# Holding each row gather until the gather two before it has landed

## The diff under test

Before it issues gather n, GpSimd also waits until gather n-2 has landed. So that a count stands for one gather alone, each row buffer gets two semaphores, one for the gathers with an even running number and one for those with an odd number; whoever reads a whole tile waits for both. The wait is left out for the first two gathers and for the last three, whose second-last goes to `end_rows`. Sizes, order of work and the pacing by half tiles stay as they are.

```diff
--- before.py
+++ after.py
@@ -111,9 +111,16 @@
     SPLIT = GF[LAST] - 5
     END_PARTS = [range(SPLIT, GF[LAST] - 2), range(GF[LAST] - 2, GF[LAST] - 1), range(GF[LAST] - 1, GF[LAST])]
 
-    def gathered_until(t):
-
-        return 16 * sum(GF[u] for u in range(t % RING, t + 1, RING))
+    def gathered_until(t, q):
+
+        return 16 * sum((sum(GF[:u]) + g) % 2 == q for u in range(t % RING, t + 1, RING)
+                        for g in range(SPLIT if u == LAST else GF[u]))
+
+    def landed_by(n):
+
+        t = max(u for u in range(TILES) if sum(GF[:u]) <= n)
+        return t % RING, 16 * sum((sum(GF[:u]) + g) % 2 == n % 2 for u in range(t % RING, t + 1, RING)
+                                  for g in range(GF[u]) if sum(GF[:u]) + g <= n)
 
     def codes_until(j):
 
@@ -276,7 +283,7 @@
         picks_squared = sem("picks_squared")
         picks_reduced = sem("picks_reduced")
         last_squared = sem("last_squared")
-        gathered = [sem(f"gathered{k}") for k in range(RING)]
+        gathered = [[sem(f"gathered{k}_{q}") for q in range(2)] for k in range(RING)]
         gathered_end = [sem(f"gathered_end{k}") for k in range(3)]
         end_squared = sem("end_squared")
         squared = sem("squared")
@@ -366,8 +373,13 @@
                     if begun_until(n) > 0:
                         pool.wait_ge(half_tile_begun, begun_until(n))
                         pool.nop(nofuse=True)
+                    if n >= 2 and not (t == LAST and g >= SPLIT + 2):
+
+                        slot, count = landed_by(n - 2)
+                        pool.wait_ge(gathered[slot][n % 2], count)
+                        pool.nop(nofuse=True)
                     at = t * F + F - GF[t] + g
-                    to, landed = rows[t % RING][:, g * W:(g + 1) * W], gathered[t % RING]
+                    to, landed = rows[t % RING][:, g * W:(g + 1) * W], gathered[t % RING][n % 2]
                     if t == LAST and g >= SPLIT:
                         to, landed = end_rows[:, g - SPLIT, BOTH], gathered_end[max(0, g - END_PARTS[0][-1])]
                     pool.indirect_dma_start(
@@ -556,7 +568,8 @@
                                         .rearrange("p (f e) -> p e f", e=E), AX.X, ALU.add).then_inc(reduced, 1)
 
             def sum_tile(t):
-                dve.wait_ge(gathered[t % RING], gathered_until(t))
+                for q in range(2):
+                    dve.wait_ge(gathered[t % RING][q], gathered_until(t, q))
                 sum_rows(t, t, 0, GF[t], picks[:, t, SUMMED, :], pick_sq[:, t, SUMMED, :])
 
             def make_x(m):
@@ -672,14 +685,16 @@
             sum_pick_squares(BLOCKS - 1, 2, TB, SUMMED, BLOCKS + 1)
             make_x(PAIR_G)
             pick(NJ - 2, 0)
-            dve.wait_ge(gathered[B0 % RING], gathered_until(B0))
+            for q in range(2):
+                dve.wait_ge(gathered[B0 % RING][q], gathered_until(B0, q))
             sum_rows(B0, B0, 0, GF[B0], sums[:, 0, BOTH], sums[:, 0, SQ])
             pick(NJ - 2, 1)
             add_lin(PAIR_G)
             make_x(A_G)
             pick_last(0)
             make_x(E_G)
-            dve.wait_ge(gathered[LAST % RING], gathered_until(LAST) - 16 * (GF[LAST] - SPLIT))
+            for q in range(2):
+                dve.wait_ge(gathered[LAST % RING][q], gathered_until(LAST, q))
             sum_rows(LAST, LAST, 0, SPLIT, sums[:, 1, BOTH], sums[:, 1, SQ])
             pick_last(1)
             add_lin(A_G)
@@ -754,7 +769,8 @@
                     ACT.Square).then_inc(squared, 1)
 
             def square_tile(t):
-                act.wait_ge(gathered[t % RING], gathered_until(t))
+                for q in range(2):
+                    act.wait_ge(gathered[t % RING][q], gathered_until(t, q))
                 square_rows(t, t, 0, GF[t])
 
             def square_sums(m):
@@ -864,7 +880,8 @@
             square_last(TB, TB + 1)
             relu1(A_G, 1)
             square_sums(E_G)
-            act.wait_ge(gathered[LAST % RING], gathered_until(LAST) - 16 * (GF[LAST] - SPLIT))
+            for q in range(2):
+                act.wait_ge(gathered[LAST % RING][q], gathered_until(LAST, q))
             square_rows(LAST, LAST, 0, SPLIT)
             relu2(A_G)
             relu1(E_G, 0)
```

## The program it belongs to

```python
sp_emb = emb_tables[fidx, sp_input]            # 2048 x 26 x 32
lin_vals = lin_tables[fidx, sp_input, 0]       # 2048 x 26
lin_output = ds_input @ lin_w.T + lin_b + jnp.sum(lin_vals, axis=1, keepdims=True)
s = jnp.sum(sp_emb, axis=1)
bi_pooled = 0.5 * (s * s - jnp.sum(sp_emb * sp_emb, axis=1))
x = jnp.concatenate([bi_pooled, ds_input], axis=1)
h = jax.nn.relu(x @ w1.T + b1)                 # 256 wide
h = jax.nn.relu(h @ w2.T + b2)                 # 128 wide
out = jax.nn.sigmoid(h @ fw.T + fb + lin_output)
```

## Baseline

| what | before |
|---|---|
| time, median of 3 runs | 462.09 us (459.86 to 464.19) |
| profiled execution, its own time | 460.8 us |
| span of its records | 459.0 us |
| TensorE busy | 413.0 us, 90% |
| VectorE busy | 332.2 us, 72% |
| ScalarE busy | 258.3 us, 56% |
| GpSimd busy | 283.3 us, 62% |
| mean granted TensorE clock | 0.944 |

### One profiled run, no edit

The page is one execution under the profiler, slowest core; times in us unless marked ns, Lnnn a source line. Parts: engine busy times, 40 slices in busy tenths (PEclk is TensorE's granted clock), DMA queues, the critical chain, the costliest instruction groups (busy, mean ns, idle before and its releaser), DMA issues.

```text
span 459.0 us, 5552 instructions
## 1 busy us (share of the span) xinstructions
PE 413.0 (90%) x1798; PEld 339.8 (74%) x1798; DVE 332.2 (72%) x358; ACT 258.3 (56%) x450; POOL 283.3 (62%) x309
## 2 busy tenths in 40 slices
PE   8899899799999899899897989979979798699897
PEld 5688778688788778778686877868868685468564
DVE  8769959676876883794887659647949598397544
ACT  6699946446286366276467616736527396261224
POOL 5667657557557657557565755756647557457560
PEclk9999999799899899899999999989989799799799
DMA  7612151111412115111152113411105111011110
GB/s 209 191 30 28 23 166 26 22 22 15 155 33 27 22 12 173 19 24 25 11 174 28 15 22 64 129 10 25 23 9 176 12 11 13 9 12 14 12 14 0
DMA packets 17126, 23.03 MB, mean 50 GB/s; under 512 B 6246, under 2 KB 16184, under 8 KB 16187
## 3 DMA queue, kind: packets, MB, share of 16 engines
q1 hardware_dynamic: 7560, 17.62, 12.0%
q0 software_dynamic: 9536, 5.05, 11.2%
HBM read 22.61 MB, written 0.04 MB: 49 GB/s over the span
## 4 chain that ended last, share of the span: by engine, by line
PE 60%; DVE 12%; issue 11%; another core or an unknown queue 9%; ACT 5%; DMA 1%; SPq 0%; DVEq 0%; ACTq 0%
PE cand L899 28%; PE cand L902 28%; DVE masked L492 3%; DVE gates L467 3%; DVE low L479 1%; ACT distance L718 1%; ACT gates L726 1%; DVE picks L552 1%; DVE pick_sq L555 1%; DMA stage<-tabs 1%; DVE pick_sums L533 1%; DVE pick_sums L547 1%; ACT high L693 1%; PE cand L946 1%
## 5 line engine op out<-in xcount | busy, mean ns | idle before, releaser
L373 POOL DMA_INDIRECT rows<-table,row_idx x293 | 277.4, 947 | 160.7 <-issue 78.6
L899 PE MATMUL cand<-high,gates 128*128 128x462 f32 x826 | 322.5, 390 | 18.1 <-issue 15.5
L902 PE MATMUL cand<-low,gates 128*128 128x462 f32 x826 | 319.3, 387 | 13.8 <-issue 13.7
L899 PEld LDWEIGHTS cand<-high,gates 128*128 128x128 f32 x826 | 162.9, 197 | 54.3 <-issue 33.3
L902 PEld LDWEIGHTS cand<-low,gates 128*128 128x128 f32 x826 | 162.7, 197 | 38.0 <-issue 19.4
L492 DVE TENSOR_TENSOR masked<-cand,mask 128x924 f32<-128x924 f32 x58 | 64.8, 1117 | 89.1 <-remote 83.0
L500 DVE TENSOR_REDUCE picks<-masked 128x66 f32<-128x924 f32 x56 | 107.3, 1916 | 1.9
L726 ACT ACTIVATE gates<-distance,one 128x512 fp32r<-128x512 bf16 (+1 forms) x128 | 83.7, 703 | 10.6 <-remote 10.6
L718 ACT ACTIVATE distance<-codes,minus_key 128x512 bf16<-128x512 f16 (+1 forms) x119 | 77.7, 703 | 0.1
L706 ACT COPY bank_b<-high 128x462 f32<-128x462 f32 x47 | 25.8, 549 | 85.9 <-issue 46.2
L467 DVE TENSOR_SCALAR gates<-bank_a,key_of 128x512 fp32r<-128x512 f32 (+1 forms) x82 | 56.0, 734 | 2.5 <-remote 2.0
(11 more groups left out here) (114 smaller groups left out, 126.4 us busy)
## 6 DMA issues: line engine op xcount, KB each, us to landing
stage<-tabs SPq DMA_DIRECT2D x7, 1617.0 KB
rows<-table,row_idx POOLq DMA_INDIRECT x293
codes<-codes_dram SPq DMA_DIRECT2D x27, 128.0 KB
stage<-tabs SPq DMA_DIRECT2D x7, 231.0 KB, 2.8
idx_raw<-sparse SPq DMA_DIRECT2D x1, 208.0 KB
w_sb<-w2t SPq DMA_DIRECT2D x1, 128.0 KB
dense_sb<-dense_cols SPq DMA_DIRECT2D x1, 120.0 KB
x_and_y<-dense_rows SPq DMA_DIRECT2D x1, 112.0 KB
```

Source lines behind the costliest of these rows:

```text
L373: pool.indirect_dma_start(out=to, out_offset=None, in_=table[:, :], in_offset=bass.IndirectOffsetOnAxis(ap=row_idx[:, at:at + 1], axis=0), ...
L899: first = nc.tensor.matmul(to, gate, high[f % 2][:, k, :], start=(k == 0), stop=False)
L902: last = nc.tensor.matmul(to, gate, low[f % 2][:, k, :], start=False, stop=(k == CHUNKS - 1))
```

## On the chip

Slower: a run takes 17.5% more time than it did.

| what | before | after |
|---|---|---|
| time, median of 10 runs | 460.84 us | 543.22 us (537.48 to 545.55) |
| ratio to before | | 1.1752, 95% interval 1.1698 to 1.1806 |
| span of the records | 459.0 us | 539.0 us |
| TensorE busy | 413.0 us, 90% | 416.1 us, 77% |
| last gather starts at | 445.4 us | 529.3 us |

A forecast was written before the change was run, and what follows sets the result against it. TensorE was taken to bound the kernel; gathers would end at 270 x 1.45 + 60 = 452 us, not near 446 us. A delay of 6 to 10 us less 3 or 4 us slack left about 6 us: 468 us, range 458 to 495 us.

The forecast's parts named there:

- A stream bound by issue becomes one bound by landing: GpSimd's gathers: the wait added to 293 of 298 makes landing, not issue (1.25 us apart), set their pace.
- A gather lands about 2.8 us after its start: GpSimd's 17 KB gathers: estimated landing 2.8 us from start, taken from a 231 KB load's 2.8 us after issue.
- Two in flight make a step of 1.4 to 1.5 us: GpSimd's gathers: landing of 2.8 us with two in flight gives this step, almost exactly the average pace of 1.49 us.
- Whole-table loads cost the gathers some 20 us: Gathers during the seven whole-table loads: 2.2 us a step over some 60 us, about 14 gathers behind, 20 us.
- A delay of 6 to 10 us, less 3 or 4 us of slack at the end: End of GpSimd's gathers and the tail: delay less the slack there leaves about 6 us.
- landing takes 2.5 us or less, so the time is 462 us: Strongest counter-case, at the gathers: the step stays near 1.3 us, the pacing absorbs it, time 462 us.

## Afterwards

### Why the prediction was wrong

**The main cause.** The new wait turned GpSimd's stream of gathers into a chain: a gather starts, lands 2.4 us later, and about 0.75 us after that the gather that waited for it starts. Two gathers fit into a round of 3.2 us, 1.6 us each, where issue alone had needed 1.25 us and the pacing had allowed 1.49 us. GpSimd's last gather started at 529.3 us in place of 445.4 us, 84 us later. From there to the end it took 9.7 us in place of 13.6 us, so the span grew by 80 us; the time rose from 460.8 to 543.2 us. About 0.5 us of each restart came from a no-op that the change put between the wait and the gather. With that no-op alone taken out, and the wait kept, the round fell to 2.67 us and the time to 483.3 us (beside 459.8 us for the kernel before): some 60 of the 82 us hang on it. With the wait taken out too, and the doubled semaphores kept, the kernel took the time of before (ratio 1.000, 0.996 to 1.004).

**"A stream bound by issue becomes one bound by landing": right.** With one gather in flight in place of two, the step was 3.13 us and the kernel took 985.2 us; with three in flight the step was 1.25 us and it took 482.0 us (466.4 us for the kernel before beside it).

**"A gather lands about 2.8 us after its start": too high.** The trace has 2.4 us, of which 0.94 us are issue. The Trainium skill, in "DMA: Bandwidth & Descriptors", section "Anatomy of one DMA — SWDGE (gpsimd) path", gives a DMA issued by GpSimd a fixed cost of about 2.0 us and its bytes over 436e3, in us, on top; for 16.9 KB that is an estimate of 2.04 us by that page. The 2.4 us measured here decide.

**"Two in flight make a step of 1.4 to 1.5 us": this is the step that failed.** It divided the landing by two and let the next gather start the moment that the rows are there. The restart of 0.75 us was missing. VectorE, waiting for the same landing, starts about 0.1 us after it (landed at 84.03 us, sum started at 84.12 us), so a restart near zero holds for some waits, but not for a gather behind a no-op. The step was 1.6 us and not 1.45. It looks small, but the pacing left only 0.24 us a gather: against 1.25 us, 0.35 us more for 298 gathers is 106 us, and the slack was 70 us, so 36 us were left over before any table load. That the step came as near as 1.45 us was partly luck: the landing, taken 0.4 us too long, made up for half of the missing restart. With the measured landing and no restart the step would have come out at the 1.25 us of issue.

**"Whole-table loads cost the gathers some 20 us": too low.** The 2.2 us a step over 60 us behind that term were a guess without a row. With each later load cut to its first 231 KB of 1617 KB, the last gather started 32 us earlier and the kernel took 508.5 us, 1.090 times the kernel before beside it. At six of the seven whole loads GpSimd stood still for 3.2 to 5.3 us until a landing (the profile puts a stop of 6.2 us at the first down to TensorE). These stops did not go away with the no-op (4.43 us at one of them), which fits the 23 us that stayed; that remainder was not split further. The step alone does not fill the time either: 297 steps of 1.6 us are 475 us, and from the first start to the last the gathers took 525 us. The shares of the no-op (60 us) and of the loads (40 us) overlap, as together they exceed the loss of 82 us; a likely reason, not shown by itself, is that with a step shorter than the pace the gathers make up for a stop, and with one of 1.6 us they cannot.

**"A delay of 6 to 10 us, less 3 or 4 us of slack at the end": failed with the step.** The slack at the end was right (13.6 us less 9.7 us, 3.9 us), though 6 to 10 us less that leave 2 to 7 and not "about 6". The delay was 84 us. It did not sit in the tail alone but passed to TensorE all along: VectorE's sum of a tile stands in its order ahead of the masked products and the low halves of the tables, so late rows held it for 152.5 us in 13 waits, and TensorE then stood for 56.1 us until low halves and for 30.7 us until masked products were made. One of these waits, in VectorE's timeline of the changed kernel (in brackets the idle time ahead of the sum and what ended it):

```profile
84.12 1.26 DVE L564 TENSOR_REDUCE picks<-rows 128x33 f32<-128x627 f32 x1 [14.84 <-DMA rows<-table,row_idx]
```

**The other side, "landing takes 2.5 us or less, so the time is 462 us": its condition held, and its time did not.** Landing was 2.4 us; the restart that the sum left out made the step 1.6 us.

**What was not the cause.** The pacing and late rows holding each other up: without the pacing wait the kernel still took 530.2 us, 1.137 times the kernel before beside it. The clock: TensorE's mean granted clock fell from 0.944 to 0.876 while it stood idle more, but its busy time went only from 413.0 to 416.1 us. The no-op by itself, where the wait is already met: with three in flight it is there just as often, and most gathers follow each other at 1.25 us.

**What stays open.** With three in flight 15 us were lost although no row shows ScalarE or VectorE waiting for rows; 11 us of it are slower matmuls at a lower granted clock (0.917 against 0.952), and what lowered it was not found.

### What to carry to other kernels

To limit the transfers in flight to k, compare k times the present step with the whole round, which is landing plus restart and not landing alone (here 2 times 1.49 us are less than the 3.2 us of a round, and 3 times 1.49 us are more); if the step has little slack, a few tenths of a microsecond each decide. Put a wait that will often be unmet on the instruction that needs it, not on a no-op ahead of it, and look in the chain for the time between the landing and the next start. A fixed pace, once lost, shows in the engines whose in-order work stands behind the late data, here VectorE and through it TensorE.

### What was new about the hardware

A no-op behind an unmet wait cost a gather 0.52 us between the no-op and the next record of GpSimd's queue, and taking it out shortened the round by 0.54 us; behind a wait already met it cost nothing that shows (idle time of 0.30 us between gathers with it and without). A likely reading is that GpSimd's queue takes up the gather in that time, and can do so ahead of the landing only if the gather holds the wait itself. The Trainium skill, in "Perfetto Trace Analysis", section "DMA Instruction — SWDGE (GPSIMD)", has a DMA instruction of GpSimd decoded and pushed into a wait queue first, where it waits for its semaphores; the shorter round without the no-op agrees with that order. The runs show the cost, not the reason itself. The landing hardly depended on how many gathers were in flight: it took 2.4 us with one and with two, with steps of 3.13 us and rounds of 3.21 us.
